# Applying the linear-attention state in 64-row halves with shared banks, and splitting weights in narrower pieces

## The edit

Output rows are the value columns of two heads, and the contraction runs over the 128 rows that hold 8 heads of 16. After the change the state is applied by four matmuls of 64 rows instead of four of 128: rows 0 to 63 (heads 0 to 3) write bank 0, rows 64 to 127 bank 1, for one sequence at a time. Both sequences use these two banks in turn, and ScalarE's copy reads both. The states of both sequences share bank 2 and are updated together, between the outputs of sequence 0 and those of sequence 1; their image has 256 columns and two buffers. Both projections share bank 3 (bank 1 for the last tile of the second pair), and one residual instruction serves both sequences. The text's denominators move to bank 3. In the last tile of the second pair, the features' transposes stand after each sequence's outputs. GpSimd splits the second weights in 128-column pieces in the first pair and in 256-column pieces in the second.

```diff
@@ -228,7 +228,7 @@
         lqbd = sb2("lqbd", [P, 2, 2, P])
         la = sb2("la", [P, 2, LH, P])
         lo = sb2("lo", [P, 2, 4, P])
-        lsbd = sb2("lsbd", [P, 2, LH * LV])
+        lsbd = sb2("lsbd", [P, 2, 2, 4 * LV])
         xl = sb2("xl", [P, 2 * TILES, D])
         linear_part.close()
 
@@ -248,6 +248,12 @@
         BANKS_FREE = (3, 7)
         BANKS_FIRST, BANKS_NEXT = (4, 6), (0, 4)
         BANK_DEN = (BANK_LQ, BANK_LK)
+        PIECE = (1, 2)
+        BANK_LOUT = 3
+
+        def last(p, i):
+            return p == PAIRS - 1 and i == TT
+
         TILE_ORDER = [3, 4, 2, 1, 0]
         FU = 2 * FH * TILES
         kv = sb3("kv", [P, 2, TILES, 2 * D])
@@ -640,10 +646,11 @@
                         op.then_inc(S["fa_xn"], 1)
 
                 for k in range(EK):
-                    part = slice((p * EK + k) * EK, (p * EK + k + 1) * EK)
-                    pool.tensor_copy(w2_h[:, part, :], w2_e[:, part, :])
-                    pool.drain()
-                    op = pool.tensor_tensor(w2_l[:, part, :], w2_e[:, part, :], w2_h[:, part, :].bitcast(F32), ALU.subtract)
+                    for j in range(0, EK, PIECE[p]):
+                        part = slice((p * EK + k) * EK + j, (p * EK + k) * EK + j + PIECE[p])
+                        pool.tensor_copy(w2_h[:, part, :], w2_e[:, part, :])
+                        pool.drain()
+                        op = pool.tensor_tensor(w2_l[:, part, :], w2_e[:, part, :], w2_h[:, part, :].bitcast(F32), ALU.subtract)
                 op.then_inc(S["w2_split"], 1)
 
                 for s in range(2):
...
@@ -915,41 +923,50 @@
             def la_outputs(p, s, i):
 
                 r = ROWS[i]
-                bank = BO + s
                 if i == 0 and s == 0:
                     pe.wait_ge(S["la_vdone"], nth(p, 2 * TILES, 2 * TT + 1))
-                if i == 0 and s == 1:
-                    pe.wait_ge(S["la_q"], nth(p, 3, 3))
+                if 2 * i + s >= 1:
+                    pe.wait_ge(S["la_lo"], nth(p, 2 * TILES, 2 * i + s))
                 if i >= 1:
                     pe.wait_ge(S["la_sbd"], nth(p, 2 * TT, 2 * (i - 1) + s + 1))
-                    pe.wait_ge(S["seq_tile"], nth(p, 2 * TILES, 2 * (i - 1) + s + 1))
-                    for g in range(4):
-                        pe.matmul(ps[:, bank, g * r:(g + 1) * r], lsbd[:, s, g * P:(g + 1) * P], lq[:, s, i * P:i * P + r],
-                                  start=(g == 0), stop=False, skip_group_check=True)
+                    for q in range(2):
+                        for a in range(2):
+                            rows_ = slice(a * HALF_ROWS, (a + 1) * HALF_ROWS)
+                            pe.matmul(ps[:, BO + a, q * P:q * P + r], lsbd[rows_, (i - 1) % 2, s, q * P:(q + 1) * P],
+                                      lq[rows_, s, i * P:i * P + r], start=(q == 0), stop=False, skip_group_check=True)
                 pe.wait_ge(S["la_masked"], nth(p, 2 * TILES, 2 * i + s + 1))
                 for h in range(LH):
-                    p0, g = LV * (h % 2), h // 2
-                    mm = pe.matmul(ps[p0:p0 + LV, bank, g * r:(g + 1) * r], lv[0:r, s, i, h * LV:(h + 1) * LV],
-                                   la[0:r, s, h, 0:r], start=(i == 0 and h < 2), stop=True, skip_group_check=True)
+                    p0, q, a = LV * (h % 2), h // 2 % 2, h // 4
+                    mm = pe.matmul(ps[p0:p0 + LV, BO + a, q * P:q * P + r], lv[0:r, s, i, h * LV:(h + 1) * LV],
+                                   la[0:r, s, h, 0:r], start=(i == 0 and q == 0), stop=True, skip_group_check=True)
                 mm.then_inc(S["la_ot"], 1)
 
-            def la_state(p, s, i):
-                if i == 0 and s == 0:
+            def la_states(p, i):
+                if i == 0:
                     pe.wait_ge(S["la_vdone"], nth(p, 2 * TILES, 2 * TILES))
-                if i >= 1:
-                    pe.wait_ge(S["la_sbd"], nth(p, 2 * TT, 2 * (i - 1) + s + 1))
-                for g in range(4):
-                    rows_ = slice(g * PAIR_ROWS, (g + 1) * PAIR_ROWS)
-                    mm = pe.matmul(ps[rows_, BS + s, 0:2 * LV], lktok[:, s, i, rows_], lv[:, s, i, 2 * g * LV:2 * (g + 1) * LV],
-                                   start=(i == 0), stop=(i == TT - 1), skip_group_check=True)
+                else:
+                    pe.wait_ge(S["la_sbd"], nth(p, 2 * TT, 2 * i))
+                for s in range(2):
+                    for g in range(4):
+                        rows_ = slice(g * PAIR_ROWS, (g + 1) * PAIR_ROWS)
+                        mm = pe.matmul(ps[rows_, BS, s * 2 * LV:(s + 1) * 2 * LV], lktok[:, s, i, rows_],
+                                       lv[:, s, i, 2 * g * LV:2 * (g + 1) * LV],
+                                       start=(i == 0 and s == 0), stop=(i == TT - 1), skip_group_check=True)
                 mm.then_inc(S["la_state"], 1)
 
-            def la_project(p, s, i):
+            def la_project(p, i):
                 r = ROWS[i]
-                pe.wait_ge(S["la_lo"], nth(p, 2 * TILES, 2 * i + s + 1))
-                for g in range(4):
-                    mm = pe.matmul(ps[0:r, BO + s, 0:D], lo[:, s, g, 0:r], w_loT[:, g, :],
-                                   start=(g == 0), stop=(g == 3))
+                if i == 0:
+                    pe.wait_ge(S["la_q"], nth(p, 3, 3))
+                else:
+                    pe.wait_ge(S["seq_tile"], nth(p, TILES, i))
+                if last(p, i):
+                    pe.wait_ge(S["la_lo"], nth(p, 2 * TILES, 2 * TILES))
+                for s in range(2):
+                    pe.wait_ge(S["la_lo"], nth(p, 2 * TILES, 2 * i + s + 1))
+                    for g in range(4):
+                        mm = pe.matmul(ps[0:r, BO + 1 if last(p, i) else BY, s * D:(s + 1) * D], lo[:, s, g, 0:r], w_loT[:, g, :],
+                                       start=(g == 0), stop=(g == 3))
                 mm.then_inc(S["la_y"], 1)
 
             for p in range(PAIRS):
...
@@ -1054,19 +1071,20 @@
                         values_text(1)
                         denominators_text()
                     else:
-                        for s in range(2):
-                            la_project(p, s, i - 1)
+                        la_project(p, i - 1)
                     la_scores(p, 1, i)
-                    for s in range(2):
-                        la_outputs(p, s, i)
-                        if i < TT:
-                            la_state(p, s, i)
-                        if i == 0 and s == 0:
-                            spread_text()
-                if p == PAIRS - 1:
-                    turn_features(0, BANKS_FIRST)
-                for s in range(2):
-                    la_project(p, s, TT)
+                    la_outputs(p, 0, i)
+                    if i < TT:
+                        la_states(p, i)
+                    if i == 0:
+                        spread_text()
+                    if i == TT and p == PAIRS - 1:
+                        pe.wait_ge(S["la_masked"], nth(p, 2 * TILES, 2 * TILES))
+                        turn_features(0, BANKS_FIRST, [0])
+                    la_outputs(p, 1, i)
+                    if i == TT and p == PAIRS - 1:
+                        turn_features(0, BANKS_FIRST, [1])
+                la_project(p, TT)
 
 
             pe.wait_ge(S["block_params"], 16 * (6 + E))
...
@@ -1525,16 +1543,18 @@
                                   ALU.mult).then_inc(S["la_masked"], 1)
 
             def la_keep_state(p, s, i):
-                dve.wait_ge(S["la_state"], nth(p, 2 * TT, 2 * i + s + 1))
-                dve.tensor_tensor(lsbd[:, s, :].rearrange("p (g h v) -> p g h v", g=4, h=2),
-                                  ps[:, 2 + s, 0:2 * LV].rearrange("p (h v) -> p h v", h=2).unsqueeze(1).broadcast_to([P, 4, 2, LV]),
-                                  hmask[:, :].rearrange("p (g h) -> p g h", g=4).unsqueeze(3).broadcast_to([P, 4, 2, LV]), ALU.mult).then_inc(S["la_sbd"], 1)
-
-            def la_residual(p, s, i):
+                if s == 0:
+                    dve.wait_ge(S["la_state"], nth(p, TT, i + 1))
+                state = ps[:, 2, s * 2 * LV:(s + 1) * 2 * LV].rearrange("p (h v) -> p h v", h=2)
+                dve.tensor_tensor(lsbd[:, i % 2, s, :].rearrange("p (q h v) -> p q h v", q=2, h=2),
+                                  state.unsqueeze(1).broadcast_to([P, 2, 2, LV]),
+                                  hquad[:, :].rearrange("p (q h) -> p q h", q=2).unsqueeze(3).broadcast_to([P, 2, 2, LV]), ALU.mult).then_inc(S["la_sbd"], 1)
+
+            def la_residual(p, i):
                 r = ROWS[i]
-                dve.wait_ge(S["la_y"], nth(p, 2 * TILES, 2 * i + s + 1))
-                at_ = seq[0:r, bass.ds((2 * p + s) * TILES + i, 1), :]
-                dve.tensor_tensor(at_, ps[0:r, s, 0:D].unsqueeze(1), at_, ALU.add).then_inc(S["seq_tile"], 1)
+                dve.wait_ge(S["la_y"], nth(p, TILES, i + 1))
+                at_ = seq[0:r, 2 * p * TILES + i:(2 * p + 1) * TILES + i + 1:TILES, :]
```

(25 more changed lines are left out.)

## The computation

```python
Q = elu(x @ W_q.T) + 1            # 8 heads of 16
K = elu(x @ W_k.T) + 1
V = x @ W_v.T                     # 8 heads of 64
S = cumsum(K_i V_j over tokens); z = cumsum(K over tokens)
num = einsum('bhti,bhtij->bhtj', Q, S)
den = maximum(einsum('bhti,bhti->bht', Q, z), 1e-6)
h = h + (num / den).reshape(B, T, 512) @ W_out.T
```

## The kernel as it stood

| What | Value |
|---|---|
| median of 3 runs | 703.04 us |
| the profiled execution | 702.37 us, span 700.6 us |
| TensorE (PE) busy | 659.2 us, 94% |
| VectorE (DVE) busy | 487.5 us, 70% |
| ScalarE (ACT) busy | 401.9 us, 57% |
| GpSimd (POOL) busy | 130.6 us, 19% |
| state applied, L927 | 128 instructions in 16 groups of 8, from 291.4 to 375.4 us |
| outputs of the tile, L932 | 320 instructions |
| weights split, L644 and L646, in 380 to 500 us | 8 instructions each, mean 668 and 1278 ns |
| mean granted clock | 0.98 |

### Its profile

One profiled execution on the slowest core, in us unless ns is written; L12 is line 12 of the kernel. 1 busy time (PEld: TensorE's weight loads), 2 busy tenths in 40 slices (PEclk: granted clock), 3 DMA queues, 4 the chain that ended last, 5 costly groups with the idle time before them and its releaser, 6 DMA issues.

```text
span 700.6 us, 13245 instructions
## 1 busy us (share of the span) xinstructions
PE 659.2 (94%) x4445; PEld 504.8 (72%) x4445; DVE 487.5 (70%) x1172; ACT 401.9 (57%) x835; POOL 130.6 (19%) x199
## 2 busy tenths in 40 slices
PE   4999999999999998899999989899999999999996
PEld 2687678768767884676677555456888888888896
DVE  4666576576657659656756777775787787778886
ACT  2465555655555565114313556478877768767684
POOL 5102300220220032313320952802000000000000
PEclk8999989999999999999999989999999999999999
DMA  4100200020035000000000000000342112111110
GB/s 122 49 2 5 75 11 4 15 71 0 4 105 131 2 1 0 2 2 1 1 2 10 2 1 1 1 1 1 68 118 60 46 54 66 45 59 28 28 33 10
DMA packets 25452, 21.71 MB, mean 31 GB/s; under 512 B 3750, under 2 KB 19500, under 8 KB 25407
## 3 DMA queue, kind: packets, MB, share of 16 engines
q1 hardware_dynamic: 24751, 20.81, 10.5%
q10 hardware_dynamic: 528, 0.15, 0.1%
q0 software_dynamic: 128, 0.16, 0.1%
HBM read 19.67 MB, written 1.28 MB: 30 GB/s over the span
## 4 chain that ended last, share of the span: by engine, by line
PE 77%; DVE 9%; issue 6%; DVEq 2%; POOL 2%; ACT 2%; POOLq 1%; ACTq 0%
PE ps L1207 15%; PE ps L1222 14%; PE ps L659 8%; PE ps L708 6%; PE ps L763 3%; PE ps L951 3%; PE ps L932 3%; PE ps L927 2%; PE ps L1092 2%; PE ps L1125 2%; PE ps L911 2%; PE ps L689 2%; PE ps L792 1%; PE ps L677 1%; PE ps L799 1%
## 5 line engine op out<-in xcount | busy, mean ns | idle before, releaser
L2041 ACT ACTIVATE hid<-ps,vcol_f 128x512 f32<-128x512 f32 (+1 forms) x160 | 107.0, 673 | 47.1 <-PE ps L1207 46.8
L1763 DVE TENSOR_TENSOR hid_l<-hid,hid_h 128x512 fp32r<-128x512 f32 (+1 forms) x160 | 103.0, 648 | 32.7 <-ACT hid_h L2043 29.4
L2043 ACT ACTIVATE hid_h<-ps,vcol_f 128x512 fp32r<-128x512 f32 (+1 forms) x120 | 80.4, 670 | 0.0
L1825 ACT ACTIVATE prob<-ps,nmax 128x512 f32<-128x512 f32 x64 | 44.0, 687 | 52.8 <-DVE nmax L1284 50.8
L708 PE MATMUL ps<-v_tok,probT 128*128 128x128 f32 x512 | 69.7, 280 | 0.7 <-DVE seq L1299 0.4
L708 PEld LDWEIGHTS ps<-v_tok,probT 128*128 128x128 f32 x512 | 64.0, 196 | 3.0 <-issue 3.0
L1207 PE MATMUL ps<-y_h,w_h 128*128 (+2 forms) x160 | 60.9, 380 | 0.1
L1207 PE MATMUL ps<-y_l,w_h 128*128 (+2 forms) x160 | 60.8, 380 | 0.0
L1207 PE MATMUL ps<-y_h,w_l 128*128 (+2 forms) x160 | 60.7, 379 | 0.0
L1222 PE MATMUL ps<-hid_h,w_l 128*128 128x512 f32 (+1 forms) x160 | 59.7, 373 | 0.0
L1222 PE MATMUL ps<-hid_h,w_h 128*128 128x512 f32 (+1 forms) x160 | 59.6, 372 | 0.0
(11 more groups left out here) (289 smaller groups left out, 1371.4 us busy)
## 6 DMA issues: line engine op xcount, KB each, us to landing
gate_b<-gimg_d SPq DMA_DIRECT2D x31, 256.0 KB, 3.2
w<-in_L_txt_W SPq DMA_DIRECT2D x8, 256.0 KB, 2.8
w_raw<-in_L_ffn_W SPq DMA_DIRECT2D x8, 256.0 KB, 3.8
w_e<-in_L_ffn_W SPq DMA_DIRECT2D x8, 256.0 KB, 4.5
gate_b<-gtxt_d SPq DMA_DIRECT2D x8, 154.0 KB, 2.9
x_in<-in_x SPq DMA_DIRECT2D x4, 256.0 KB, 3.8
out<-seq SPq DMA_DIRECT2D x4, 256.0 KB
w_k<-in_L_txt_Wk SPq DMA_DIRECT2D x4, 64.0 KB, 1.8
```

The source lines that it names most:

```text
L1763: dve.tensor_tensor(hid_l[:, e % 2, f, 0:width], hid[:, n % 4, 0:width], hid_h[:, e % 2, f, 0:width].bitcast(F32), ALU.subtract).then_inc( ...
L1825: act.activation(prob[:, n % 2, :], ps[:, n % 2, :], ACT.Exp, bias=nmax[:, n:n + 1], accum_out=psum_e[:, n:n + 1]).then_inc(S["prob_ready" ...
L2041: op = act.activation(hid[:, n % 4, 0:width], ps[:, n % 4, 0:width], ACT.Gelu_apprx_tanh, bias=bias)
L2043: op = act.activation(hid_h[:, e % 2, f, 0:width], ps[:, n % 4, 0:width], ACT.Gelu_apprx_tanh, bias=bias)
```

## A guess before measuring

TensorE was taken to set the pace in the linear stage, and the chain VectorE, ScalarE, TensorE in the feature loop. 703.0 - 7 + 1.4 - 2 = 695.4 us, range 691 to 700 us.

## Measured

Faster: a run takes 1.4% less time than it did.

The changed kernel takes 696.28 us (median of 20 runs), and the kernel before 705.46 us (median of 20, among them the three shown above). The ratio of the times is 0.9863, with a 95% interval of 0.9841 to 0.9886: 1.4% faster. It compares only executions in the faster of two states in which executions fall (16 of the changed kernel's 20), so it isn't exactly the quotient of the medians. The profiled execution took 694.92 us, with a span of 692.9 us (700.6 before).

The account below looks back on a forecast made before the run.

Parts of the forecast that it names:

- The overlap: Linear stage, applying the state: four 64-row matmuls in two banks take 0.65 instead of 1.09 us, 16 times, saving 7 us.
- The part given back: Linear stage: second sequence's outputs wait for ScalarE's copy, about 0.1 us per tile, 0.6 us in one text tile; together 1.4 us.
- VectorE relieved off the path: Linear stage: halved state copies and merged residuals relieve VectorE, which is off the path; no time counted.
- The narrower pieces: Feature loop: shorter GpSimd pieces let VectorE in earlier, though GpSimd is busy longer in total; 2 us gained.
- a slower kernel: Halves run one after another and added GpSimd instructions delay VectorE: about 706 us; chance of slower by over 1% 0.03.

Follow-up runs that it names:

- the linear part alone: Whole change except that GpSimd still splits 512 columns at a time in both pairs, against the kernel before: 696.49 us, ratio 0.9924.

## Looking back

### Why the prediction was right, and which terms were off

The main cause of the gain: in the linear stage the state is applied by 64-row matmuls in two halves of TensorE's rows, and the two halves run side by side. A group of four takes 0.65 us where four matmuls of 128 rows took 1.09 us, in 16 groups. With the whole change but full rows in these matmuls (each bank then also gets the other half's part), the linear stage took 98.8 us, against 98.9 us in the kernel before and 91.7 us with the halves at the same clock: 7.1 of the 7.2 us are the halves.

**The overlap, forecast at 0.65 us a group and 7 us in all, was right.** Measured were 0.64 to 0.65 us and 7.1 us. The forecast read the overlap from scores in strips of 32 rows. It is the pairing of different rows that counts: with all four matmuls in the same 64 rows, the other half of the state left out, a group took 1.08 us, as long as with 128 rows. The Trainium skill, "TensorE: Matmul & The Clock Gate", "Why this matters for your kernels", says that matmuls with few contracted rows run concurrently when each has a row group of its own, and that a single one of 32 rows takes as long as one of 128. The traces agree, here with 64 rows: 0.65 us for two halves and 1.08 us for one half alone. The sequence of the four makes no difference: with both matmuls of one half first, the group still took 0.65 us. Whether TensorE's own queue or a later step of compilation puts the pairs together was not tried.

**The part given back, forecast at 1.4 us, was the mis-sized step.** The forecast had two waits for ScalarE's copy, because the sequences now share their output banks: 0.6 us in one tile where nothing stands in the gap, and 0.1 us in each of eight others, where the state updates stand there. Both are found. In the text tile of pair 0 nothing stands between the sequences' outputs, and TensorE waits for ScalarE's copy; these rows are from the run with the linear part alone:

```profile
312.99 0.75 PE L940 MATMUL ps<-la,lv 77*64 77x77 f32 x16
314.28 0.67 PE L935 MATMUL ps<-lq,lsbd 64*128 64x77 f32 x8 [0.53 <-ACT lo L1986]
```

From the one sequence's outputs to the next group there are 1.29 us, and in the kernel before 0.69 us: 0.60 us, as forecast. In three tiles of each pair the gap between the sequences is 0.76 us, where two state updates took 0.70 us before: 0.06 us instead of 0.1 us. In the first tile of each pair there is no state to apply yet, and no such wait. What the forecast left out is time won by the same change. In the first tile of the kernel before, TensorE waited between the two outputs for VectorE's division of the text queries:

```profile
343.14 0.35 PE L659 MATMUL ps<-ident,lrexp 77*128 77x77 f32 x2
343.90 1.09 PE L932 MATMUL ps<-la,lv 128*64 128x128 f32 x16 [0.41 <-DVE lq L1516]
```

From these transposes to the outputs of sequence 1 there were 0.76 us. After the change 0.28 us are left: the text's denominators have moved to bank 3, out of the bank of those outputs, which no longer wait for the division. This is the run with full rows:

```profile
340.38 0.35 PE L666 MATMUL ps<-ident,lrexp 77*128 77x77 f32 x2
340.66 1.09 PE L940 MATMUL ps<-la,lv 128*64 128x128 f32 x16
```

Over both pairs that makes 0.60 us and six times 0.06 us given back, 1.0 us, and twice 0.48 us won. Smaller differences nearly cancel. So banks, order and merged copies together are worth 0.1 us (98.9 against 98.8 us), not minus 1.4 us.

**VectorE relieved off the path: right.** The run with full rows keeps all of VectorE's savings and has no gain in the linear stage.

**The narrower pieces, forecast at 2 us: 2.8 us in the trace, only part of it by the mechanism foreseen.** Alone they made the kernel 0.56% faster, about 3.9 us (interval from nothing to 7.7 us, which doesn't tell it from 2 us). In the traces the feature stage took 100.8 us with them alone instead of 103.6 us, and the gain is in the first pair: the same work, from the stage's first matmul to the pair's last exponential, took 46.9 and 49.8 us with 512 columns and 44.1 to 45.2 us in the five runs with 128 columns. With 256 columns in the second pair no gain is clear. The direct part is what the forecast saw: the scaling of 77x589 averages 846 ns over its eight instructions in the kernel before and 545 ns with the narrower pieces alone. The scaling of 128x512 took longer instead, 608 ns against 534. TensorE's longest wait for a scaling in the first pair fell from 1.77 us to 0.58 us in the changed kernel. The forecast left out the clock. In the first pair's stretch just named the mean granted clock was 0.93 and 0.86 with 512 columns, and 0.96 to 1.00 with 128. At equal mean clock over the whole feature stage, 0.95, the kernel before took 103.6 us and the whole change with full rows 102.4 us. From this I estimate 1.2 us for shorter waits, less than the 2 us forecast, and the rest for the clock; each of these stage times is from one execution. Whether the wide pieces bring the clock down is open: it fell after a wait of 1.77 us in the kernel before, but stayed at 1.00 through one of 2.01 us, and in the linear stage of the changed kernel it fell where no wait in the 7 us before was longer than 0.78 us. So that this term came near its size is in part luck.

The Trainium skill, "SBUF — State Buffer", "Who interferes with whom", says that an instruction of VectorE in a two-port mode contends with GpSimd for a shared port pair, that whichever issues first has the pair for its whole instruction, and that the other is blocked. No trace shows the mode, but the durations agree in the order: beside a 512-column subtraction the 0.60 us scaling took 1.57 us, beside a 128-column one 0.76 us, and where the scaling came first, GpSimd's 0.45 us became 0.63 us.

**The sum.** 695.4 us was forecast. The ratio measured, 0.9863, makes 693.4 us of the 703.0 us from which the forecast started. The difference of 2 us has the sign of both mis-sized terms, the 1.4 us that were not given back in sum and the pieces with the clock. The forecast feared a slower kernel if the halves ran one after the other and only the new waits were left. The run with all four matmuls in one half shows such a linear stage. It took 100.3 us, 1.4 us more than in the kernel before, but with pair 0 at a mean clock of 0.96. With full rows, where a group takes as long and the clock stayed at 1.00, it took 98.8 us. So even then the linear stage would not have been slower.

### What to carry to other kernels

A matmul that contracts over a block-diagonal image can be cut into row halves with a bank each, and the halves then run side by side; the cut pays only where both halves are busy at once, as a 64-row matmul alone took as long as one of 128 rows. When banks are shared to make this possible, put work that is due anyway, here the state updates, in the gap where the copy must end, and look for old waits that the new placing removes. Where GpSimd works beside a chain in which VectorE takes part, try smaller instructions, even though its own busy time grows: 128 columns instead of 512 helped here, and for 256 no gain was clear. Compare stages at equal granted clock before you credit a change with the time.

### What the runs showed of the hardware that was not expected

- The order of the four matmuls didn't matter: 0.65 us with the halves in turn and in sequence, 1.08 us with one half alone.
- Long waits and the lower clock did not go together one to one. The clock fell to 0.5 at the end of TensorE's wait of 1.77 us, at about 409.2 us, and stayed there until about 416.1 us. Through the wait of 2.01 us at 448.8 to 450.8 us of the same execution it stayed at 1.00, and in the changed kernel it fell at about 284.4 us, where the waits around were 0.49 and 0.78 us.
- The clock's low stretches move between executions of similar kernels: in pair 0 of the linear loop the changed kernel took 40.8 us at a mean clock of 0.96, and the same linear code took 39.3 us at 1.00 in another run. One profiled pair of executions would have put the linear gain at 5.7 us instead of 7.2 us.
